# A selective-scan kernel on one core: the input spread over four row groups of TensorE, the state projection in two column groups, and the squares of the deviations written elsewhere

### What is the reference?

```python
xr, gate = jnp.split(x @ W_in.T, 2, axis=-1)
xr = xr + t_emb[:, None, :]
xc = silu(causal_depthwise_conv_4_taps(xr, W_conv) + b_conv)
xn = layernorm(xc) * ln_g + ln_b
Bm, Cm, dt = jnp.split(xn @ W_xproj.T, 3, axis=-1)
dt = jnp.tanh(dt @ W_dt.T + b_dt) * 0.01
A = -jnp.tanh(A_log)
Ad = 1.0 + dt * A
Bd = Bm * jnp.minimum(jnp.linalg.norm(xn, axis=-1, keepdims=True), 1.0)
def step(h, inputs):                      # h: 16 states x 1024
    ad, bd, xt, ct = inputs
    h = jnp.clip(h * ad[:, :, None] + bd[:, :, None] * xt[:, None, :], -10.0, 10.0)
    return h, jnp.einsum('bd,bdh->bh', ct, h)
y = scan(step) + D * xn
out = x + y * silu(gate) @ W_out.T
```

### What does the change do?

`spread` takes the two items in four row groups of 32 in place of two: item i and column half h are the rows from 64h + 32i, and the order is item by item, with both halves of an item one after the other. For that `stack` holds at each partition only one half of the columns and `[2, HALF]` of it for the pair of groups, `cf` holds every item's coefficients twice (for the upper and for the lower 64 partitions), `wd` has twice the columns, and eight transposes in two halves (`wt0`, `wt1`) take the place of four. `cf` is one buffer, where it was two; the upload of `stack` goes in eight transfers for each step, where it was three. The projection is turned round: the weights (padded from 48 to 64 columns) are stationary and `xct` moves, even and odd blocks in two column groups of 64; ScalarE copies the result to `xps`, and a product with `idn2` adds the two parts and turns them back. The squares of the deviations, of which only their sum is used, go into `xct` and no longer into `xhi`. `high_part` stands earlier in ScalarE's order, and `low_yg` ahead of `projections` in VectorE's.

```diff
 
 HALVES = {
     0: ["tr0", "xp", "ou", "ga0", "ga1"],
-    1: ["tr1", "xrA", "xrB", "sm", "wt"],
+    1: ["tr1", "xrA", "xrB", "sm", "wt0", "wt1"],
 }
 BODY = {b: [f"{u}.{j}" for j in range(TPC) for u in HALVES[b]] for b in HALVES}
 BEFORE = {0: ["first0", "first2", "tr0.1", "xp.1", "xrB.1"],
-          1: ["first1", "first3", "tr1.1", "xrA.1", "sm.1", "wt.1"]}
+          1: ["first1", "first3", "tr1.1", "xrA.1", "sm.1", "wt0.1", "wt1.1"]}
 AFTER = {0: ["ou.0"], 1: []}
...
         wo_hi = sb("wo_hi", [P, KI, DM], F32R)
         wo_lo = sb("wo_lo", [P, KI, DM], F32R)
-        wxg = sb("wxg", [P, KI, NPROJ])
+        wxw = sb("wxw", [P, KI * NPROJ + HROWS - NPROJ])
+        wxg = wxw[:, 0:KI * NPROJ].rearrange("p (k x) -> p k x", k=KI)
+        idn2 = sb("idn2", [P, NPROJ])
+        xps = sb("xps", [P, P])
         wc = sb("wc", [P, KI, TAPS])
         wsum = sb("wsum", [P, KI])
         bc = sb("bc", [P, KI])
...
         xhi = sb("xhi", [P, DI], F32R)
-        stack = sb("stack", [P, TS, DI], F32R)
+        stack = sb("stack", [P, TS, 2, HALF], F32R)
         dx = [sb(f"dx{p}", [P, DI]) for p in range(2)]
         sg = sb("sg", [P, DI])
...
         ip = sb("ip", [P, ITEMS])
         lim = [sb(f"lim{p}", [P, 2, ITEMS]) for p in range(2)]
-        wd = sb("wd", [P, TS, NG * NB, 4], F32R)
-        cf = [sb(f"cf{p}", [P, TS, P], F32R) for p in range(2)]
+        wd = sb("wd", [P, TS, 2, 2, 2 * NB, 4], F32R)
+        cf = sb("cf", [P, TS, 2, P], F32R)
         lhc = [sb(f"lhc{p}", [P, NG, TS, BSET]) for p in range(2)]
 
         st = sb("st", [P, 6, DI])
...
-            def stack_part(U, t, part, src):
-
-                st32 = stack[:].bitcast(F32)
-                sp.dma_start(st32[part:P:4, t, :], src[t:P:TS, :]).then_inc(stacked[t], 16)
-
             def stack_high(U, t):
 
                 sp.wait_ge(x_done, ITEMS * (U - 1) + NG * (t + 1))
                 apart(sp)
-                for part in (0, 2):
-                    stack_part(U, t, part, xhi[:].bitcast(F32))
+                high_parts(U, t)
+
+            def high_parts(U, t):
+
+                for q in range(2):
+                    for h in range(2):
+                        src = xhi[64 * q + t:64 * q + 64:TS, h * HALF:(h + 1) * HALF].bitcast(F32)
+                        sp.dma_start(st32[64 * h:64 * h + 64:2, t, q, :], src.unsqueeze(1).to_broadcast([2 * NB, 2, HALF]))\
+                            .then_inc(stacked[t], 16)
+
+            def low_parts(U, t, src):
+
+                for q in range(2):
+                    for h in range(2):
+                        sp.dma_start(st32[64 * h + 1:64 * h + 64:4, t, q, :],
+                                     src[64 * q + t:64 * q + 64:TS, h * HALF:(h + 1) * HALF]).then_inc(stacked[t], 16)
 
...
                     mm = nc.tensor.transpose(ps[:, b * P:(b + 1) * P], xct[:, 4 * h + b, :], idn[:])
                 mm.then_inc(bank_ready[bank], 1)
 
-            def project_bcd(half, U, p, j, c):
+            def project_parts(U, j, c):
 
                 bank, _ = bank_use(f"xp.{j}", c)
-                if half == 0:
-                    pe.wait_ge(*vacant(f"xp.{j}", c))
-                for blk in range(4 * half, 4 * half + 4):
-                    mm = nc.tensor.matmul(wb[bank][:, 0:NPROJ], xct[:, blk, :], wxg[:, blk, :],
-                                          start=(blk == 0), stop=(blk == KI - 1))
-                if half == 1:
-                    mm.then_inc(bank_ready[bank], 1)
+                pe.wait_ge(*vacant(f"xp.{j}", c))
+                for i in range(KI // 2):
+                    for g in range(2):
+                        mm = nc.tensor.matmul(wb[bank][HROWS * g:HROWS * (g + 1), 0:P], wxw[:, (2 * i + g) * NPROJ:(2 * i + g) * NPROJ + HROWS], xct[:, 2 * i + g, :],
+                                              start=(i == 0), stop=(i == KI // 2 - 1), tile_position=(0, HROWS * g))
+                mm.then_inc(xp_parts, 1)
+
+            def project_sum(U, j, c):
+
+                bank, _ = bank_use(f"xp.{j}", c)
+                pe.wait_ge(xp_copied, U + 1)
+                nc.tensor.matmul(wb[bank][:, P:P + NPROJ], xps[:], idn2[:], start=True, stop=True).then_inc(bank_ready[bank], 1)
 
             def gate(h, first, end, T, j, c):
                 if first == 0:
                     mm = nc.tensor.transpose(ps[:, v * P:(v + 1) * P], x3[:, v, :], idn[:])
                 mm.then_inc(bank_ready[bank], 1)
 
-            def turn_wd(U, j, c):
-                bank, _ = bank_use(f"wt.{j}", c)
+            def turn_wd(half, j, c):
+
+                bank, _ = bank_use(f"wt{half}.{j}", c)
                 ps = wb[bank]
-                pe.wait_ge(*vacant(f"wt.{j}", c))
-                for t in range(TS):
-                    mm = nc.tensor.transpose(ps[:, t * P:(t + 1) * P], wd[:, t, :, :].bitcast(F32).rearrange("p n c -> p (n c)"), idn[:])
+                pe.wait_ge(*vacant(f"wt{half}.{j}", c))
+                for i in range(4):
+                    t, q = 2 * half + i // 2, i % 2
+                    part = wd[:, t, q, :, :, :].bitcast(F32).rearrange("p h n c -> p (h n c)")
+                    mm = nc.tensor.transpose(ps[:, i * P:(i + 1) * P], part, idn[:])
                 mm.then_inc(bank_ready[bank], 1)
 
-            def spread(T, m, p, ready):
-
-                t, g0 = m // 2, 2 * (m % 2)
-                if m == 0:
+            def spread(T, m, ready):
+
+                t, q = m // 2, m % 2
+                if ready is not None:
                     pe.wait_ge(*ready)
-                if g0 == 0:
-                    pe.wait_ge(stacked[t], 48 * (T + 1))
+                if q == 0:
+                    pe.wait_ge(stacked[t], STACKED * (T + 1))
                 pe.wait_ge(clip_done, ITEMS * T + 2 * m + CLIP0)
-                for h in range(2):
-                    for i in range(2):
-                        rows = slice(32 * (g0 + i), 32 * (g0 + i) + 32)
-                        mm = nc.tensor.matmul(px[i][:, h * HALF:(h + 1) * HALF], cf[p][rows, t, :],
-                                              stack[rows, t, h * HALF:(h + 1) * HALF], start=True, stop=True,
-                                              tile_position=(32 * (g0 + i), 0))
-                        if h == 1:
-                            mm.then_inc(x_done, 1)
+                for i in range(2):
+                    for h in range(2):
+                        rows = slice(64 * h + 32 * i, 64 * h + 32 * i + 32)
+                        mm = nc.tensor.matmul(px[i][:, h * HALF:(h + 1) * HALF], cf[rows, t, q, :], stack[rows, t, q, :],
+                                              start=True, stop=True, tile_position=(64 * h + 32 * i, 0))
+                    mm.then_inc(x_done, 1)
 
             def contract(T, t, p):
 
...
-                        spread(T, 0, j, read_out(f"wt.{jb}", cb))
+                        spread(T, 0, read_out(f"wt0.{jb}", cb))
                         contract(T - 1, TS - 1, 1 - j)
                         turn_xc(0, U, 1 - j, j, c)
                         turn_xc(1, U, 1 - j, j, c)
-                        spread(T, 1, j, None)
-                        project_bcd(0, U, 1 - j, j, c)
+                        spread(T, 1, None)
+                        project_parts(U, j, c)
                         input_blocks(f"xrA.{j}", q, 0, f, c)
-                        project_bcd(1, U, 1 - j, j, c)
                         turn_yg(0, T, 1 - j)
                         turn_yg(1, T, 1 - j)
+                        project_sum(U, j, c)
                         input_blocks(f"xrA.{j}", q, 1, f, c)
-                        spread(T, 2, j, None)
+                        spread(T, 2, None)
                         contract(T, 0, j)
                         project_out(0, T, j, c)
                         project_out(1, T, j, c)
-                        spread(T, 3, j, None)
+                        spread(T, 3, None)
                         input_blocks(f"xrB.{j}", q + 1, 0, f, c)
                         input_blocks(f"xrB.{j}", q + 1, 1, f, c)
-                        spread(T, 4, j, None)
+                        spread(T, 4, read_out(f"wt1.{jb}", cb))
                         contract(T, 1, j)
                         project_out(2, T, j, c)
                         if j == 0:
...
                             turn_coefs(U, j, c)
-                        spread(T, 5, j, None)
+                        spread(T, 5, None)
                         gate(0, 0, KD, T, j, c)
-                        spread(T, 6, j, None)
+                        spread(T, 6, None)
                         contract(T, 2, j)
                         gate(1, 0, 1, T, j, c)
-                        spread(T, 7, j, None)
-                        turn_wd(U, j, c)
+                        spread(T, 7, None)
+                        turn_wd(0, j, c)
                         gate(1, 1, KD, T, j, c)
+                        turn_wd(1, j, c)
             contract(TILES - 1, TS - 1, 1)
             for h in range(2):
```

(88 more changed lines are left out.)

### Where does the old version spend its time?

One profiled execution on the slowest core, in us unless ns is written; L12 is line 12 of the kernel. 1 busy time (PEld: TensorE's weight loads), 2 busy tenths in 40 slices (PEclk: granted clock), 3 DMA queues, 4 the chain that ended last, 5 costly groups with the idle time before them and its releaser, 6 DMA issues. The chain is left out here.

```text
span 4865.4 us, 93550 instructions
## 1 busy us (share of the span) xinstructions
PE 4755.4 (98%) x27759; PEld 2959.0 (61%) x27759; DVE 3632.3 (75%) x4913; ACT 2955.6 (61%) x7734; POOL 3267.7 (67%) x2739
## 2 busy tenths in 40 slices
PE   7999999999999999999999999999999999999999
PEld 4666666666656666666666566666666666666565
DVE  4777777777777777777777777777777777777776
ACT  6665566566656655665666566556665665665565
POOL 5666666666666666666666666666666666666666
PEclk8999999999999999999999999999999999999999
DMA  3112221221221112212211211122122112211221
GB/s 118 65 67 71 75 69 63 82 71 63 71 79 67 67 69 78 69 63 79 72 66 67 81 68 67 67 80 69 63 77 75 65 67 76 73 67 64 82 69 64
DMA packets 192940, 348.00 MB, mean 72 GB/s; under 512 B 33296, under 2 KB 99856, under 8 KB 192800
## 3 DMA queue, kind: packets, MB, share of 16 engines
q1 hardware_dynamic: 192928, 347.86, 20.7%
HBM read 111.01 MB, written 33.82 MB: 30 GB/s over the span
## 5 line engine op out<-in xcount | busy, mean ns | idle before, releaser
L969 DVE CUSTOM_DVE_ANT_0 st<-px,st,lim 128x1024 f32<-128x1024 f32 x2032 | 2635.6, 1339 | 743.9 <-PE px L432 487.4
L786 POOL TENSOR_TENSOR tap<-tap,later 128x512 f32<-128x512 f32 x786 | 1023.3, 1302 | 57.6 <-ACT later L598 16.4
L365 PE MATMUL wb<-xt,win 128*128 128x256 f32 x4192 | 998.3, 387 | 13.1 <-DMA win<-in_w_in 13.1
L446 PE MATMUL py<-st,lhc 128*32 128x512 f32 x8208 | 988.4, 599 | 1.7 <-DVE yt_lo L984 1.6
L365 PEld LDWEIGHTS wb<-xt,win 128*128 128x128 f32 x4192 | 771.2, 191 | 150.1 <-issue 46.7
L432 PE MATMUL px<-stack,cf 32*128 32x512 f32 x4096 | 749.9, 443 | 66.5 <-DVE st L969 47.2
L598 ACT ACTIVATE later<-wb,wc 128x256 f32<-128x256 f32 x1572 | 646.7, 503 | 0.0
L432 PEld LDWEIGHTS px<-stack,cf 32*128 32x128 f32 x4096 | 303.0, 183 | 414.4 <-DVE st L969 246.3
L446 PEld LDWEIGHTS py<-st,lhc 128*32 128x32 f32 x8208 | 214.2, 109 | 498.1 <-issue 492.4
L811 POOL TENSOR_TENSOR xn<-xn,grow 128x1024 f32<-128x1024 f32 x129 | 307.4, 2383 | 294.9 <-ACT xn L625 294.9
L795 POOL TENSOR_TENSOR nmean<-sums 128x1 f32<-128x1 f32 x129 | 24.9, 193 | 710.9 <-ACT xn L614 710.9
(11 more groups left out here) (106 smaller groups left out, 7021.8 us busy)
## 6 DMA issues: line engine op xcount, KB each, us to landing
stack<-xhi SPq DMA_DIRECT2D x1032, 128.0 KB, 2.0
stack<-xn SPq DMA_DIRECT2D x516, 128.0 KB, 2.1
xt<-in_xT SPq DMA_DIRECT2D x66, 512.0 KB, 4.1
res<-in_xtok SPq DMA_DIRECT2D x129, 256.0 KB, 2.6
out<-res SPq DMA_DIRECT2D x129, 256.0 KB, 2.2
sg<-in_xT SPq DMA_DIRECT2D x128, 256.0 KB, 3.0
win<-in_w_in SPq DMA_DIRECT2D x2, 1024.0 KB, 8.8
st<-in_w_out SPq DMA_DIRECT2D x1, 2048.0 KB, 7.8
```

The costliest lines, as they stand in the source:

```text
L365: mm = nc.tensor.matmul(wb[bank][:, part * CH:(part + 1) * CH], win[:, kd, blk * P:(blk + 1) * P], xt[:, kd, :], start=(kd == 0), stop=(kd ...
L446: mm = nc.tensor.matmul(py[g * BSET:(g + 1) * BSET, h * HALF:(h + 1) * HALF], lhc[p][:, g, t, :], state(t, g)[:, h * HALF:(h + 1) * HALF], ...
L786: nc.gpsimd.tensor_tensor(acc, acc, later[q % 2][tap - 1][:, :, :, 0:n].rearrange("p k n x -> p (k n) x"), ALU.add)\
L969: nc.vector._custom_dve(ADD_SAT, out=state(t, g), in0=px[i % 2][:], in1=before, s0=lim[p][:, 0, col:col + 1], s1=lim[p][:, 1, col:col + 1] ...
```

### What were the times without the change?

| what | value |
|---|---|
| time, median of 3 (lowest to highest) | 4866.08 us (4864.91 to 4866.89) |
| the profiled execution: its own time, its span | 4867.29 us, 4865.4 us |
| TensorE matmuls busy | 4755.4 us (98%), 27759 instructions |
| TensorE weight loads busy | 2959.0 us (61%) |
| VectorE busy | 3632.3 us (75%) |
| ScalarE busy | 2955.6 us (61%) |
| GpSimd busy | 3267.7 us (67%) |
| granted TensorE clock, mean | 0.995 of full |

### What did the forecast say?

The prediction took TensorE's work, 98% busy, to bound each tile; 7 x 0.22 + 0.2 - 0.3 = 1.45 us a tile, 128 times, gave 185 us less, so 4680 us, with about 4940 us as the opposite case.

### Faster or slower?

Change in run time: -2.5%.

The kernel takes 4744.78 us (median of 4, 4743.87 to 4745.81), against 4866.49 us (median of 4) for the kernel before. The ratio is 0.975 (95% interval 0.9733 to 0.9767): 121.7 us less, 0.95 us for each of the 128 tiles.

A forecast was written before the change was run, and what follows sets the result against it.

The forecast's parts named there:

- TensorE's work sets the length of a tile: Whole tile: TensorE is busy for 98% of the span, so a tile of 38.0 us lasts as long as its TensorE work.
- A spread with four groups is one round and the stagger of the starts, 0.44 us, 0.22 less: Each spread on TensorE: about 0.44 us in place of 0.66, 0.22 us less, eight times a tile, 1.76 us.
- VectorE starts about 0.2 us earlier: VectorE's first update after a spread: starts about 0.2 us earlier, because both halves of item 0 come first.
- In the stretch of the projection TensorE will stand for GpSimd's product with the gate, so that of 0.8 us 0.2 is left: Projection and one spread, before the transposes of `dx`: TensorE waits for GpSimd's product, so 0.2 of 0.8 us counts.
- VectorE's loop doesn't take the gain back: VectorE's updates between spreads: their loop of 3.45 us starts about 0.2 us earlier, so the spread's gain stays.
- More work for ScalarE, about 1.3 us a tile, shouldn't set the end: ScalarE: copies of the projection and coefficients add about 1.3 us a tile at 61% busy, without setting the end.
- Four more transposes cost 0.42 us, a third of it in a gap, 0.3 net: Transposes of `wd` on TensorE: four more add 0.42 us, a third where TensorE waited for VectorE anyway; 0.3 us counted.
- More transfers shouldn't set the end: Transfers: their larger number should not set the kernel's end.
- the bad case: First spread of each tile: many smaller transfers or the single `cf` hold it up by 2 us, about 4940 us.

### Why was the prediction right in its direction and too high in its gain?

The main cause of the 121.7 us is the spread over four row groups: a spread takes 0.43 us of TensorE's order in place of 0.66, eight times a tile. The time between two spreads fell by this saving, 0.22 to 0.23 us, in four of the eight stretches of a tile, and three of these are as short with the old projection and VectorE's old order (3.32, 4.08 and 3.28 us). With the new spread, the old projection and the squares in a buffer that nobody needs then, the kernel takes 4735.6 us, 131 us less than before. The second condition is where the squares of the deviations go: with this put back alone the kernel takes 4962.8 us, 218 us more than the changed kernel and 96 more than the kernel before. The new projection brings nothing: with its place for the squares and VectorE's new order, but with the old spread, it took 5.9 us off the kernel before, and with the new spread the kernel with the old projection and the squares in y's buffer is 9.2 us faster than the changed one. The earlier place of `high_part` on ScalarE and the single `cf` are in both and were not tried alone.

Point by point (the spreads of a tile are counted from first to eighth; even and odd tiles are those with `j` = 0 and 1):

- "TensorE's work sets the length of a tile": right as a mean, but not for every stretch. Four of the eight stretches between spreads (first to second, third to fourth, fourth to fifth, seventh to eighth) shrank by 0.217 to 0.231 us, the whole saving of a spread.
- "A spread with four groups is one round and the stagger of the starts, 0.44 us, 0.22 less": right, 0.43 us and 0.23 less. The Trainium skill (TensorEngine Tiling (Array Packing), section Tiling Modes) says that different tiles of the array can load weights and multiply in parallel; the trace agrees, with four products of 32 rows in 0.43 us where two and two took 0.66, which is 1.5 times as fast and not twice.
- "VectorE starts about 0.2 us earlier": right, the first update starts 0.63 us after the spread in place of 0.85.
- "In the stretch of the projection TensorE will stand for GpSimd's product with the gate, so that of 0.8 us 0.2 is left": the mechanism is right, and the size was still too good, 0.062 us. TensorE waits 0.41 us for `dx` there; with that product halved the kernel takes 4676.7 us, 68 us less. The wait also takes away the 0.21 us by which the next weights are otherwise loaded ahead.
- "VectorE's loop doesn't take the gain back": this is the step that failed. From the sixth to the seventh spread nothing was saved, 4.11 us before and after, where 0.22 was expected. In odd tiles VectorE's chain (it starts when TensorE has turned the coefficients: decays of 1.6 us, then two updates of 2.6 us) ends after TensorE's work, 4.47 us in both kernels; 0.5 us taken out of the chain made it 3.96 us and the kernel 33 us faster. The chain could be seen in the kernel before, where TensorE already stood 0.74 us for it in each odd tile (the lines below, of an odd tile of that kernel) and now stands 0.98; the prediction had looked at the update loop of plain stretches only. In even tiles (3.75 us in both) the gate's product behind the spread uses the bank of the output product, and it starts 0.76 us after the spread in both kernels, when ScalarE has copied the bank out. The longer spread had covered most of that wait, and the shorter one leaves TensorE idle for 0.26 us; this is read from the traces alone.

```profile
2450.46 0.30 DVE L913 TENSOR_REDUCE wb<-wb 128x16 f32<-128x128 f32 x1 [1.73 <-PE wb L410]
...
2452.18 2.59 DVE L969 CUSTOM_DVE_ANT_0 st<-px,st,lim 128x1024 f32<-128x1024 f32 x2
...
2454.82 0.73 PE L432 MATMUL px<-stack,cf 32*128 32x512 f32 x4 [0.74 <-DVE st L969]
```

- "More work for ScalarE, about 1.3 us a tile, shouldn't set the end": it was 1.5 us a tile (2955.6 us busy before, 3152.0 after), and in two stretches of even tiles TensorE waits for ScalarE. One is that of the sixth to the seventh spread, which was as long before. The other, the fifth to the sixth, gave 0.128 us and not 0.22 over all tiles: in even tiles, where it gave 0.07, the coefficients' turn wants a bank that ScalarE reads out only then (its weights wait 0.35 us for that). This wasn't tried either.
- "Four more transposes cost 0.42 us, a third of it in a gap, 0.3 net": nearly right for the transposes, which added 0.27 us. But the last stretch grew by 0.138 us and not by 0.08, because the spread in it gave only 0.14 us: the first transposes behind it start 0.53 us after it and not 0.43, as they wait for VectorE's part of `wd`.
- Together: forecast 7 x 0.22 + 0.2 - 0.3 = 1.44 us a tile, measured 0.95. Of the 0.49 us missing, 0.22 lie in the sixth stretch (sixth to seventh spread), 0.14 in the projection's, 0.09 in the fifth, and the rest in the last.
- "More transfers shouldn't set the end": right for the changed kernel, and only because of the squares. `stack` is issued in 32 transfers a tile in place of 12, at 0.62 us each on the queue (2.46 us for four). The last one was issued before the tile's first spread in the kernel before; now it is issued 5.5 (even tiles) or 6.2 us (odd tiles) after it and lands some 7 us after it. The old place of the squares was the source of these transfers, and a square had to wait for them: with it put back, ScalarE idles for 2.4 us in an odd tile, then copies y 2.2 us later, and TensorE idles for 1.5 us; in even tiles TensorE idles for 0.76 us. The forecast of the bad case named the transfers and nearly the time (4940 us), but the first spread of a tile as their victim; it was the square and the contract behind it, so that the nearness of the time is luck. The single coefficient buffer cost nothing that the stretches show. The Trainium skill (DMA: Bandwidth & Descriptors, section Rules for kernel authors) advises to coalesce small transfers, since under 64 KB they are mostly overhead. The trace agrees in kind: 64 KB and 32 KB transfers took the same 0.62 us to issue and 1.9 and 1.8 us to land, and 128 KB ones took 0.6 us and 2.0 in the kernel before.

### What carries over to other kernels?

When a layout change splits an upload into many more transfers, look for everything that waits for its last one, above all a write into its source, and move throwaway results elsewhere. A gain on the busiest engine is real only in those stretches where no other engine's chain ends within that gain of it: divide a period by its recurring instructions, and subtract, stretch by stretch, for even and odd passes apart. A small saving whose stretch ends on a wait for another engine should be tried without it: here the new projection added code and a copy and was worth nothing as long as another engine's product ended later.

### What did the runs show of the hardware?

- Four products of 32 x 128 with 512 columns on four row groups take 0.43 us from start to next start, as two rounds on two groups took 0.66: the second round costs 0.23 us. If the one round over four groups costs as much, the rest (0.2 us) is paid once for each spread; this split is an estimate from the two figures.
- Issue time on the queue goes by the number of transfers and not by their size: 0.62 us for 64 KB and for 32 KB, and about 0.6 for 128 KB. The issuing of `stack`'s transfers fills 18.9 us of a tile of 36.3 us on the queue (32 at a median of 0.59 us, with short gaps between them), where it filled 7.2 of 37.2.
- Taking away an idle time of 0.41 us of TensorE shortened its stretch by 0.63 us: the waiting products also loaded their first weights 0.21 us less ahead.
